# A decoder layer's FFN on TensorE: output tiles 0 to 2 in another order of products, with two small moves on VectorE and Pool

### What does this kernel compute?

```python
x = x + attn(_layernorm(x), w_qkv, b_qkv, w_out, b_out)   # 16 heads of 16, sparse mask
x = x + xattn(_layernorm(x), ctx, ctx, mask, Wq, Wk, Wv)  # one head, softmax over 375
h = gelu(_layernorm(x) @ ternary(W1).T + b1)              # 1024 wide, exact gelu
x = x + h @ ternary(W2).T + b2
```

### What was edited?

On TensorE the products of output tiles 0 and 1 are interleaved by kind: first the high products of blocks 0 to 6 of both tiles, then the low products of blocks 0 to 5 of both, then the last three of each. All high products of tile 2 go ahead of the transposes of half 1, its low products behind them. On Pool the last bias addition (sequence 7) waits for these transposes. On VectorE `spread(1, 1)`, the aggregation of half 1's statistics for the cross attention, stands ahead of `cross_residual(0)` instead of behind it. The products are the same ones.

```diff
@@ gpsimd
                                            ALU.subtract).then_inc(hlp_ok, 1)
+                if b == B - 1:
+                    pool.wait_ge(x3p_ok, 2 * KD)
                 pool.wait_ge(x2_ok, b + 1)
                 pool.tensor_tensor(x_s[:, b, :], x1_s[:, b, :], b2_s[:], ALU.add).then_inc(xb2_ok, 1)
@@ vector
             residual(B - 1)
+            spread(1, 1)
             cross_residual(0)
 
-            spread(1, 1)
             cross_max(2)
@@ tensor
+            def out_high(j, fs):
+                half = (P * j + P - 1) // HT
+                for f in fs:
+                    if f == 0:
+                        after(pe, y2_ok, j - 3)
+                    wait_high(pe, FB * half + f)
+                    pe.matmul(banks[OUT[j % 4]][:, 0:D], hh_s[:, f, P * j:P * j + P], w2_r[:, f, :],
+                              start=(f == 0), stop=False)
+
+            def out_low(j, fs):
+                half = (P * j + P - 1) // HT
+                for f in fs:
+                    wait_low(pe, FB * half + f)
+                    mm = pe.matmul(banks[OUT[j % 4]][:, 0:D], hl_s[:, f, P * j:P * j + P], w2_r[:, f, :],
+                                   start=False, stop=(f == FB - 1))
+                if fs[-1] == FB - 1:
+                    mm.then_inc(f_ok, 1)
+
             def ffn_out(j):
-                ...
+                out_high(j, range(FB - 1))
+                out_low(j, range(FB - 2))
+                out_high(j, (FB - 1,))
+                out_low(j, (FB - 2, FB - 1))
@@ tensor, the order of the calls
-            ffn_out(0)
-            ffn_out(1)
+            for j in range(2):
+                out_high(j, range(FB - 1))
+            for j in range(2):
+                out_low(j, range(FB - 2))
+            for j in range(2):
+                out_high(j, (FB - 1,))
+                out_low(j, (FB - 2, FB - 1))
+            out_high(2, range(FB))
             ffn_in(1)
-            ffn_out(2)
-            ffn_hidden(1, 0)
-            ffn_hidden(1, 1)
-            for f in range(2, FB):
+            out_low(2, range(FB))
+            for f in range(FB):
                 ffn_hidden(1, f)
```

More of the change, by code:

```diff
@@ L1280, in ffn_hidden @@
                 mm.then_inc(hp_ok, 1)
-            def ffn_out(j):
[L1283 to L1295, removed]
+            def out_high(j, fs):
[14 more added lines that the diff above has]
+                    mm.then_inc(f_ok, 1)
+            def ffn_out(j):
+                out_high(j, range(FB - 1))
+                out_low(j, range(FB - 2))
+                out_high(j, (FB - 1,))
+                out_low(j, (FB - 2, FB - 1))
             pe.wait_ge(ld_s, 64)
```

### What did one profiled run look like?

How to read it: one execution, slowest core, us unless ns; L and a number is a source line. 1 busy time by engine, 2 the same in 40 slices (tenths; PEclk the granted TensorE clock), 3 DMA queues, 4 the chain that set the end, 5 groups by cost and what they waited for, 6 DMA issues and landing times.

```text
span 156.2 us, 3856 instructions
## 1 busy us (share of the span) xinstructions
PE 148.0 (95%) x1441; PEld 125.5 (80%) x1441; DVE 106.3 (68%) x273; ACT 74.5 (48%) x167; POOL 74.8 (48%) x110
## 2 busy tenths in 40 slices
PE   6988989998999999999999999999999998899993
PEld 2445977997889889889878986988889976899792
DVE  0599989996569668678745773767587478648821
ACT  0414574653564564563636424443347875149300
POOL 3343180689610799997999957215510125000000
PEclk9999999999999999999999999999999999999999
DMA  4999916667998499733333100210011100021022
GB/s 127 295 354 362 399 43 179 178 178 190 224 231 205 132 260 224 252 145 130 134 126 132 66 0 0 61 33 19 11 29 34 29 2 28 8 67 34 0 67 67
DMA packets 11882, 19.73 MB, mean 126 GB/s; under 512 B 1972, under 2 KB 8820, under 8 KB 11608
## 3 DMA queue, kind: packets, MB, share of 16 engines
q1 hardware_dynamic: 11128, 18.53, 39.4%
q10 hardware_dynamic: 704, 0.90, 2.0%
q0 software_dynamic: 32, 0.07, 0.2%
HBM read 12.15 MB, written 0.92 MB: 84 GB/s over the span
## 4 chain that ended last, share of the span: by engine, by line
PE 62%; DVE 21%; issue 6%; POOL 3%; ACT 3%; DMA 3%; ACTq 0%; DVEq 0%
PE bank L1014 9%; PE bank L1087 8%; PE bank L998 8%; PE bank L1293 7%; PE bank L1234 6%; PE bank L1125 5%; PE bank L1114 4%; DVE hl_s L879 4%; PE bank L1277 4%; PE bank L1103 3%; DMA x_s<-x 3%; DVE rest_s L698 2%; PE bank L1133 2%; DVE xn_s L691 2%; DVE stats L645 2%
## 5 line engine op out<-in xcount | busy, mean ns | idle before, releaser
L514 ACT ACTIVATE pt_s<-bank 112x448 f32<-112x448 f32 x32 | 16.5, 543 | 15.8 <-PE bank L1114 15.8
L785 DVE TENSOR_REDUCE nmax<-bank 112x4 f32<-112x448 f32 x32 | 18.5, 615 | 1.5 <-PE bank L1103 1.5
L357 POOL TENSOR_SCALAR low_s<-w_s,thr 128x512 f32<-128x512 f32 x8 | 12.7, 1586 | 8.2 <-DMA k_st<-part_s 8.2
L645 DVE BATCH_NORM_STATS2 stats<-x_s 112x6 f32<-112x256 f32 x24 | 9.6, 422 | 6.1 <-DMA x_s<-x 5.6
L438 POOL TENSOR_TENSOR x_s<-x_s,b_s 112x256 f32<-112x256 f32 x8 | 6.0, 748 | 16.2 <-DVE x_s L859 16.2
L395 POOL TENSOR_TENSOR part_s<-rest_s,part_s 128x448 bf16<-128x448 f32 x8 | 8.5, 1064 | 9.4 <-ACT part_s L461 9.3
L1087 PE MATMUL bank<-k_st,q_st 96*112 96x112 bf16 x128 | 11.9, 215 | 0.7 <-issue 0.5
L358 POOL TENSOR_SCALAR w_s<-w_s,thr 128x512 f32<-128x512 f32 x8 | 12.6, 1570 | 0.0
L879 DVE TENSOR_TENSOR hl_s<-h_s,hh_s 128x448 fp32r<-128x448 f32 x14 | 9.1, 661 | 5.0 <-ACT hh_s L596 4.9
L1234 PE MATMUL bank<-p2t_s,ctx_r 125*128 125x112 f32 x96 | 12.0, 275 | 0.0
L1087 PE MATMUL bank<-q_st,k_st 96*112 96x112 bf16 x128 | 11.9, 215 | 0.0
(11 more groups left out here) (125 smaller groups left out, 370.5 us busy)
## 6 DMA issues: line engine op xcount, KB each, us to landing
ctx_t<-ctx_cols SPq DMA_DIRECT2D x4, 750.0 KB, 18.0
ctx_r<-ctx_rows SPq DMA_DIRECT2D x4, 750.0 KB
w_s<-w_t SPq DMA_DIRECT2D x2, 1024.0 KB, 10.6
q_st<-part_s SPq DMA_DIRECT2D x12, 112.0 KB, 2.3
k_st<-part_s SPq DMA_DIRECT2D x12, 112.0 KB, 2.3
q_st<-part_s SPq DMA_DIRECT2D x6, 224.0 KB, 4.0
k_st<-part_s SPq DMA_DIRECT2D x6, 224.0 KB, 5.7
x_s<-x SPq DMA_DIRECT2D x2, 448.0 KB, 5.9
```

The costliest lines, as they stand in the source:

```text
L357: pool.tensor_scalar(low_s[:, c % 2, :], wf[:, sl], thr[:, 2, i:i + 1], None, ALU.is_lt).then_inc(low_ok, 1)
L514: act.activation(pt_s[:, g, :, :], banks[2 + g % 2][0:S, 0:GH * S].rearrange("p (h s) -> p h s", h=GH), ACT.Exp, scale=DH ** -0.5).then_in ...
L645: dve.bn_stats(stats[:, n, b, :], (x_s if n == 0 else x1_s)[:, b, :]).then_inc(st_ok, 1)
L785: dve.tensor_reduce(nmax[:, b % 2, GH * g:GH * g + GH], banks[score_bank(b, g)][0:S, 0:GH * S].rearrange("p (h s) -> p h s", h=GH), AX.X, ...
```

### How long did it take before?

| | |
|---|---|
| time, median of 3 runs | 157.79 us (157.75 to 158.21) |
| profiled execution: time, span | 157.95 us, 156.2 us |
| PE busy | 148.0 us, 95% |
| DVE busy | 106.3 us, 68% |
| ACT busy | 74.5 us, 48% |
| POOL busy | 74.8 us, 48% |
| chain that ended last, by engine | PE 62%, DVE 21%, issue 6%, POOL 3%, ACT 3%, DMA 3% |
| granted TensorE clock | 1.0 |

### What was predicted before the run?

The prediction took TensorE's unbroken chain, apart from its waits at the inverse root and between the FFN's halves, as the bound. Savings of 0.55 + 1.3 = 1.85 us off 157.79 gave 155.9 us, between 155.2 and 156.8.

### Faster or slower?

Change in run time: -1.3%.

| | before | after |
|---|---|---|
| time, median | 157.92 us (157.75 to 158.21) | 155.87 us (155.52 to 156.10) |
| ratio to before | | 0.9865 (95% interval 0.9852 to 0.9878) |
| profiled execution: time, span | 157.95, 156.2 us | 155.52, 153.7 us |
| PE / DVE / ACT / POOL busy | 148.0 / 106.3 / 74.5 / 74.8 us | 147.0 / 105.4 / 74.3 / 74.5 us |
| chain, PE / DVE / POOL | 62 / 21 / 3% | 68 / 18 / 1% |

The ratio stands for about 2.1 us. The work is the same; the share of the chain that is TensorE rose and those of VectorE and Pool fell.

A forecast was written before the change was run, and what follows sets the result against it.

The forecast's parts named there:

- 0.55 us at the inverse root: Half 1's first query transposes, 92 to 98 us: aggregates ahead of one residual close TensorE's 0.59 us wait, saving 0.55 us.
- 1.3 us between the halves of the FFN: Between the FFN's halves: finished high parts fill TensorE's wait for half 0's last low parts, saving 1.3 us.
- 42 products and the transposes run without gaps behind high part 6: FFN between halves: from 130.56 us, 5.0 us of products plus transposes end at 136.4 us, where the chain had 138.1.
- The normalized rows come about when TensorE reaches them: Before half 1's FFN transposes: rows first due at 135.0 us, VectorE 0.4 us sooner, TensorE there at 134.5.
- Held back, Pool's bias addition makes VectorE 0.4 us sooner: FFN low parts: the addition, which made two take 1.69 us, waits past the transposes, so VectorE is 0.4 us sooner.
- Eight low products and the first high products roughly cover the split of the transposed rows: Behind half 1's transposes: tile 2's low products, 0.95 us, and the first high products roughly cover VectorE's split.
- The way to the slower side: Half 1's transposed rows: held addition collides with their split, both gains lost, 0.5 us added, 158.3 us; slower has chance 0.03.

### Why was the prediction right?

The kernel went from 157.92 to 155.87 us, ratio 0.9865 (0.9852 to 0.9878). The forecast was 155.9 us from two savings, 0.55 us at the inverse root and 1.3 us between the halves of the FFN.

**Main cause: TensorE no longer waits for low parts between the FFN's halves, since tiles 0 and 1 are interleaved.** It accounts for 1.05 to 1.15 us of the 2.1; 0.7 us more come from the root's aggregates put first. Before, the weight loads of the output products stood still for them:

```profile
PEld bank L1293 <- DVE hl_s L879: 1.4, 3, 0.8
PEld bank L1277 <- ACT h_s L584: 0.6, 2, 0.3
PEld bank L1293 <- DVE hh_s L885: 0.3, 1, 0.3
```

These are the waits of TensorE's weight loads from 127 to 140 us, with their sum, their number and the longest. In the changed kernel from 126 to 138 us there are only

```profile
PEld bank L1279 <- ACT h_s L586: 0.6, 2, 0.3
PEld bank L1290 <- DVE hh_s L887: 0.3, 1, 0.3
```

The 1.4 us of waits for low parts (hl_s) are gone; what came back in their place is 0.19 us in half 1's first products, told below. With tiles 0 and 1 put back in sequence and all else kept the kernel took 157.07 us, ratio 0.9938: 1.15 us of the 2.1 were lost with this one part (1.05 us in the trace), and TensorE's weight loads waited 0.8 us for the last low part again. The new order alone, without the moves on VectorE and Pool, gave 157.08 us beside 158.19, no wait of a weight load for a low part of the hidden blocks, and 1.20 us in the trace from the cast of high part 6 to the end of half 1's first eight products (10.19 to 8.99).

Step by step:

- *The root's aggregates put first close a 0.59 us gap, 0.55 us saved.* The mechanism was right and the size low: 0.72 us in the trace (6.86 to 6.14 us from the last residual to the transposes), and the aggregation's move alone gave ratio 0.9956 (0.9943 to 0.9970), 0.7 us. The gap of 0.59 us was not the whole price. Behind the gap the chain gives the two transposes 0.41 us, and without it 0.29, so 0.12 us more came back: their row is 0.41 us long in both traces, but without the gap its first 0.12 us overlap the products ahead (96.97, where these end at 97.09). From there on TensorE is bound without a break, and the next stretch measured 31.70 and 31.67 us: all of it reached the FFN.
- *42 products and the transposes run without gaps behind high part 6, reaching 136.4 us where the chain had 138.1.* The terms of that sum give 136.3. They took until 135.61 in a trace that is 0.95 us earlier at that point, that is 136.56. The price of 0.119 us each held behind the wait (1.42 us for twelve), but the first eight products took 1.22 us instead of 0.95. From the cast of high part 6 to half 1's first products the stretch shrank by 1.57 us, from 8.54 to 6.97.
- *The normalized rows come about when TensorE reaches them.* They were done at 133.50, and the transposes began at 133.90 in the chain, so the rows were 0.4 us ahead. It is the high products of tile 2, 0.95 us ahead of them, that make this so: with these put behind, TensorE was there at 133.13 and needed 1.31 us for transposes that take 0.77, and the kernel took 156.24 us beside 155.97.
- *Held back, Pool's bias addition makes VectorE 0.4 us sooner.* It was 0.54 us (1.69 to 1.15 us for the two low parts). I had counted this as what keeps the rows on time. In the old order it was worth its full 0.54 us (with the hold as the only change the ratio was 0.9959, 0.9944 to 0.9973), in the new order only 0.18 by the traces (8.99 to 8.81), since there the products of other tiles cover the wait; most of the 0.18 is that the transposes no longer take 0.89 us but 0.77. The two remedies treat the same wait, so in the traces their gains do not add up: alone they give 1.20 and 0.54 us, together 1.38.
- *Eight low products and the first high products roughly cover the split of the transposed rows.* The size was fair, the cover was not as told: the first eight products of half 1 took 1.84 us instead of 1.65, 0.19 given back. Their first high product cannot cover the first low part of the transposed rows, since the program has it wait for that part (`x3l_ok`): the part was done at 135.50, and the weight load began at 135.56, 0.2 us later than at the pace of the loads ahead of it (0.12 us each). The second low part came at 136.04, and the first product with a low part began 0.52 us behind the first high one, where it was 0.41 before. Hence 1.38 us net, where 1.3 was forecast.

```profile
135.56 0.30 PEld L1279 LDWEIGHTS bank<-xh_t,w_r 128*128 128x128 f32 x2
...
136.08 0.56 PE L1279 MATMUL bank<-xl_t,w_r 128*128 128x448 f32 x2
```

- *The way to the slower side: the held addition collides with the split of the transposed rows, and half 1's chain gives nothing back.* Only the wait behind tile 2's short cover came, the 0.19 us above, and not by the held addition: with the new order alone, where Pool adds earlier, these eight products took 1.86 us too. From the first eight products' end to the last addition both traces have the same length (13.80 and 13.72 us): the serial chain of half 1 begins with TensorE's first products and moved up as a whole. And the held addition did not slow VectorE:

```profile
134.75 0.75 POOL L440 TENSOR_TENSOR x_s<-x_s,b_s 112x256 f32<-112x256 f32 x1 [5.45 <-PE bank L994]
134.88 1.16 DVE L874 TENSOR_TENSOR xl_t<-bank,xh_t 128x448 fp32r<-128x448 f32 x2 [1.38 <-ACT xh_t L579]
```

The pair took 1.16 us in the trace before too, where Pool was idle beside it. The Trainium skill ("SBUF — State Buffer", "Who interferes with whom") says that a VectorE instruction with two inputs in SBUF contends with a GpSimd instruction that reads SBUF, and one with at most one SBUF input, outside the two-port modes, does not. The trace agrees on both: the low part of the hidden block, with both inputs in SBUF, took at most 1157 ns beside Pool's addition and at most 627 ns without it, while the low part of the transposed rows, with one input in PSUM, took 614 to 626 ns in both traces.

What the timings leave open is the split between the order and the hold: 0.9939 (0.9924 to 0.9955) for the order alone could be 0.7 to 1.2 us, and what is left for the hold in the new order is 0.5 us by the ratios, uncertain by some 0.4 us (an estimate from the three ratios). The 0.18 us rests on the trace of the new order alone against two of the changed kernel, which agree within 0.03 us (8.81 and 8.84). The 0.35 us of tile 2's high products ahead of the transposes is 0.27 us by medians whose intervals overlap.

### What carries over to other kernels?

When an engine waits in order for the last pieces of a serial producer while finished pieces of other outputs lie in memory, interleave the outputs by the readiness of their inputs; here that closed 1.4 us of waits for low parts with the same products. Count the work left behind the last arrival, not the busy share: TensorE was 95% busy, yet 2.1 us were to be had. Two cures of one wait share its length, so price each of them with the other in place (by the traces 0.54 us alone, 0.18 beside the reordering; the timings are too coarse to confirm it).

### What did the runs show of the hardware beyond what was expected?

- At the cross attention's pair of transposes a gap cost more than its idle time. With 0.59 us of idle in front they took 0.41 us of the chain, without it 0.29, in the same two instructions, as their start then lies under the end of the products ahead.
- VectorE's subtraction of two SBUF operands was held up by Pool's addition for 0.53 us (1157 against at most 627 ns), while a subtraction that reads PSUM ran at 614 to 626 ns whether Pool added beside it or not.
- VectorE's cast of high part 6, on the chain in both kernels, took 0.92 us beside Pool's low part (129.10 to 130.26 before), while the other four casts of this form took 0.39 us each with Pool idle. By that difference, an estimate, half a microsecond is left there; no run tested whether Pool is its cause.
